# The first half's router layers of a gated cross-attention and mixture-of-experts block in another order, with one scan and one set of logits moved

## The diff under test

1. **The scan of tile 5.** `hits_of(NT - 3)` stood in the last tile's loop after chunk 6; it now stands after the loop, ahead of `hits_of(NT - 2)`. POOL issues the last `gather_pair` ahead of `own_row(NT - 2)` and `first_of(NT - 3)`.
2. **Logits.** In period 4 (T <= 4) PE makes the logits of step u + 1 in step u, ahead of `weigh`. From there on they go round six banks (3, 4, 5, 0, 1, 2), since the maxima no longer use 0 to 2.
3. **The router's layers, first half.** Another `HIDDEN_AT`: block 3's last matmul of layer 1 comes a step later, after the projection L1629, and in layer 2 the HI parts of blocks 0 and 1 both come ahead of block 0's LO part. DVE makes its rows by a table of its own, `LOW_AT`: row 0 in step 2, rows 1 and 2 in step 4 (after `x1` of tile 6), row 3 in step 6 (after the division of tile 7). ACT copies `attT` first in each step.
4. **Unrounded rows, both halves.** For odd k ACT makes `h1_f` by a second activation; DVE makes it for even k only.

```diff
-        HIDDEN_AT = {0: [(1, 0, HI)], 1: [(1, 0, LO), (1, 1, HI), (1, 1, LO), (1, 2, HI), (1, 2, LO)],
-                     2: [(1, 3, HI), (1, 3, LO)], 4: [(2, 0, HI), (2, 0, LO)], 6: [(2, 1, HI), (2, 1, LO)],
-                     8: [(2, 2, HI), (2, 2, LO)]}
+        HIDDEN_AT = {0: [(1, 0, HI)], 1: [(1, 0, LO), (1, 1, HI), (1, 1, LO)], 2: [(1, 2, HI), (1, 2, LO), (1, 3, HI)],
+                     3: [(1, 3, LO)], 4: [(2, 0, HI)], 5: [(2, 1, HI)], 6: [(2, 0, LO)], 7: [(2, 1, LO), (2, 2, HI)],
+                     8: [(2, 2, LO)]}
+        LOW_AT = {2: [0], 4: [1, 2], 6: [3]}
...
             products_of(NT - 2)
             index_of(NT - 2)
+            gather_pair(NT - 1)
+            own_row(NT - 2)
             first_of(NT - 3)
-            own_row(NT - 2)
-            gather_pair(NT - 1)
             first_of(NT - 2)
...
                 act.activation(to, bank(n % 4), ACT.Relu, bias=consts[:, c + k:c + k + 1]).then_inc(done, 1)
+                if layer == 1 and k % 2:
+                    if n >= 2:
+                        act.wait_ge(s_h1l, n - 1)
+                    act.activation(h1_f[:, 1, :], bank(n % 4), ACT.Relu, bias=consts[:, c + k:c + k + 1]
+                                   ).then_inc(s_h1fa, 1)
...
-                    if c == 6 and i >= SEARCHED:
+                    if c == 6 and SEARCHED <= i < NT - 1:
                         hits_of(i - 2)
...
+            hits_of(NT - 3)
             hits_of(NT - 2)
...
+                if k % 2 == 0:
+                    if m >= 2:
+                        dve.wait_ge(s_h1l, m - 1)
+                    c = C_B + E * KH + k
+                    dve.tensor_scalar(h1_f[:, 0, :], bank(m % 4), consts[:, c:c + 1], 0.0, ALU.add, ALU.max
+                                      ).then_inc(s_h1f, 1)
+                    dve.wait_ge(s_h1f, pair_of)
+                else:
+                    dve.wait_ge(s_h1fa, pair_of)
+                dve.tensor_tensor(h1_lo[:, k, :], h1_f[:, k % 2, :], h1_hi[:, k, :].bitcast(F32), ALU.subtract
...
-                            for layer, k in rows_at(s - 1):
-                                if layer == 1:
-                                    low_rows(0, k)
+                            for k in LOW_AT.get(s, ()):
+                                low_rows(0, k)
...
-                    pe.wait_ge(s_h1f, n + 1)
+                    pe.wait_ge(s_h1fa if k % 2 else s_h1f, KH // 2 * half + k // 2 + 1)
...
+                            if period < NQ or T > 4:
+                                logits(u, jobs_at(T, u))
+                            else:
+                                if s == 0:
+                                    pe.wait_ge(s_p1u, len(jobs))
+                                    logits(u, ())
+                                if s + 1 < steps:
+                                    logits(u + 1, ())
                         for v in weighed_at(T, u):
                             weigh(v)
```

More of the change, by code:

```diff
@@ L830, in attention_act @@
                                 act.wait_ge(s_lg, n + 1)
-                                act.activation(probs[u % len(probs)][:, b * HB:(b + 1) * HB, :], bank(logit_banks(T)[n % len(logit_banks(T))]), ACT.Exp,
+                                act.activation(probs[u % len(probs)][:, b * HB:(b + 1) * HB, :], bank(logit_bank(T, n)), ACT.Exp,
                                                scale=SCALE).then_inc(s_ex, 1)
@@ L841, in attention_act @@
                             act.copy(xn_hi[:], bank(4)).then_inc(s_xTs, 1)
-                        if period == NQ + 1 and s == 3:
+                        if period == NQ + 1:
                             for layer, k in rows_at(s - 1):
@@ L1061, in low_rows @@
             def low_rows(half, k):
-                m = KH * half + k
+                m, pair_of = KH * half + k, KH // 2 * half + k // 2 + 1
                 dve.wait_ge(s_h1s, m + 1)
[L1065 to L1070, removed]
-                dve.tensor_tensor(h1_lo[:, k, :], h1_f[:, m % 2, :], h1_hi[:, k, :].bitcast(F32), ALU.subtract
+                if k % 2 == 0:
[8 more added lines that the diff above has]
+                dve.tensor_tensor(h1_lo[:, k, :], h1_f[:, k % 2, :], h1_hi[:, k, :].bitcast(F32), ALU.subtract
                                   ).then_inc(s_h1l, 1)
@@ L1531, in attention_pe @@
                 pe.wait_ge(s_qa, NT)
-                jobs, steps, n = max_jobs(T), NG * T, 0
+                jobs, steps = max_jobs(T), NG * T
                 hu = 2 if T <= 4 else 1
@@ L1576, in max_job, with logits @@
                     last.then_inc(s_p1, 1)
+                def logits(u, take):
+                    q, (g, t) = u // steps, divmod(u % steps, T)
+                    for b in range(GH // HB):
+                        n = u * (GH // HB) + b
+                        if probs_freeing(T, n):
+                            pe.wait_ge(s_ex, probs_freeing(T, n))
+                        for j in range(b * HB, (b + 1) * HB):
+                            col = logit_bank(T, n) * HALF + (j - b * HB) * W
+                            last = pe.matmul(ps[:, col:col + W], k_blk[:, j, t * P:(t + 1) * P],
+                                             q_rows[:, g, q * W:(q + 1) * W], start=True, stop=True)
+                        last.then_inc(s_lg, 1)
+                        for m in (take[(len(take) + 1) // 2:] if b else take[:(len(take) + 1) // 2]):
+                            max_job(m)
                 for m in jobs_at(T, -1):
@@ L1581, in attention_pe @@
                     for s in range(steps):
[L1582 removed]
+                        u = (period - 1) * steps + s
                         if period <= NQ:
[L1585 to L1586 removed]
                             if s == 0:
[L1588 to L1589 removed]
+                                pe.wait_ge(s_nmrow[period - 1], 32)
+                            if u == 0:
                                 pe.wait_ge(s_p1u, len(jobs_at(T, -1)))
[L1591 to L1602 removed]
+                            if period < NQ or T > 4:
[6 more added lines that the diff above has]
+                                    logits(u + 1, ())
                         for v in weighed_at(T, u):
```

31 lines of the change are left out of this document (8 added, 23 removed).

## The computation

```python
qp = ln(x) @ Wq.T
idx = argmax(qp @ ctx.T, -1)            # one of 6404 context rows for each token
mem = ctx[idx]                          # the rows hit: 1024 keys, most of them repeats
mk, mv = split(mem @ Wkv.T)             # 8 + 8 numbers, shared by 16 heads
attn = softmax(heads(qp) @ mk.T / sqrt(8))
x1 = x + tanh(g_xattn) * (heads_joined(attn @ mv) @ Wc.T)
xn = ln(x1)
h1 = relu(xn @ rW1 + rb1)               # router, 512 wide
h2 = relu(h1 @ rW2 + rb2)               # 512 wide
scales = softmax(h2 @ rW3 + rb3)        # 8 experts, the best 2 are taken
out = x1 + tanh(g_ffn) * sum over the 2 experts of scale * expert(xn), capacity 160 per expert
```

## Where the time went without the edit

| what | us |
|---|---|
| median of 3 runs (lowest, highest) | 330.16 (327.82, 330.47) |
| the profiled execution, its own time | 328.57 |
| its span | 326.7 |
| busy: PE, DVE, ACT, POOL | 285.6, 201.8, 155.3, 88.0 |

### One profiled run, no edit

The page is one execution under the profiler, slowest core; times in us unless marked ns, Lnnn a source line. Parts: engine busy times, 40 slices in busy tenths (PEclk is TensorE's granted clock), DMA queues, the critical chain, the costliest instruction groups (busy, mean ns, idle before and its releaser), DMA issues.

```text
span 326.7 us, 5441 instructions
## 1 busy us (share of the span) xinstructions
PE 285.6 (87%) x1821; PEld 220.1 (67%) x1821; DVE 201.8 (62%) x704; ACT 155.3 (48%) x333; POOL 88.0 (27%) x175
## 2 busy tenths in 40 slices
PE   4899998999898687869999898899779989878993
PEld 2688998999786235447767666565556654358993
DVE  4585555665899776988787868221822817634344
ACT  1675454455443015757666666587413220045630
POOL 3874124464655431006400001000006000344000
PEclk9999999999999969999999999799999997799998
DMA  7822555566200000038180000100001000011002
GB/s 218 270 105 98 177 183 190 167 219 218 92 18 17 16 14 14 1 117 307 22 244 0 6 0 3 37 2 2 0 2 38 3 0 0 13 37 22 13 0 66
DMA packets 18460, 24.11 MB, mean 74 GB/s; under 512 B 2120, under 2 KB 14986, under 8 KB 18426
## 3 DMA queue, kind: packets, MB, share of 16 engines
q1 hardware_dynamic: 16836, 20.39, 18.7%
q0 software_dynamic: 1184, 3.14, 4.2%
q10 hardware_dynamic: 406, 0.16, 0.2%
HBM read 12.62 MB, written 10.93 MB: 72 GB/s over the span
## 4 chain that ended last, share of the span: by engine, by line
PE 49%; DVE 23%; DMA 11%; issue 9%; POOL 5%; ACT 3%; DVEq 0%; ACTq 0%; POOLq 0%
PE ps L1542 7%; PE ps L1596 6%; DVE mx L1141 4%; PE ps L1574 4%; DMA kd_blk<-m_rows,chunk_row 3%; PE ps L1716 3%; DMA pair<-in_ctx_dram,at 3%; PE ps L1722 3%; PE ps L1745 2%; PE ps L1488 2%; DVE kv_nat L1132 2%; PE ps L1482 2%; DVE kv_nat L965 2%; PE ps L1483 2%; PE ps L1422 2%
## 5 line engine op out<-in xcount | busy, mean ns | idle before, releaser
L1422 PE MATMUL ps<-shared,q_hi 128*128 128x400 f32 (+1 forms) x128 | 46.6, 364 | 2.7 <-DVE best L965 1.9
L726 ACT ACTIVATE gain<-ps 128x400 f32<-128x400 f32 (+1 forms) x64 | 32.3, 505 | 32.6 <-PE ps L1424 29.9
L1141 DVE TENSOR_REDUCE mx<-ps 128x1 f32<-128x384 f32 x84 | 40.9, 547 | 9.5 <-PE ps L1574 9.4
L1423 PE MATMUL ps<-shared,q_hi 128*128 128x400 f32 (+1 forms) x128 | 44.2, 345 | 0.0
L965 DVE CUSTOM_DVE_ANT_0 kv_nat<-ps,gain 128x400 f32<-128x400 f32 (+1 forms) x64 | 35.6, 570 | 13.7 <-PE ps L1424 11.1
L1424 PE MATMUL ps<-shared,q_lo 128*128 128x400 f32 (+1 forms) x128 | 44.1, 344 | 0.0
L831 ACT ACTIVATE kv_nat<-ps 128x512 f32<-128x512 f32 x72 | 39.3, 601 | 9.3 <-PE ps L1596 8.7
L1596 PE MATMUL ps<-q_rows,k_blk 128*128 128x256 f32 x192 | 40.5, 304 | 2.3 <-DVE mx L1132 1.7
L1596 PEld LDWEIGHTS ps<-q_rows,k_blk 128*128 128x128 f32 x192 | 32.1, 194 | 8.1 <-issue 3.5
L1574 PE MATMUL ps<-k_blk,q_rows 128*128 128x384 f32 x84 | 28.5, 365 | 1.5 <-DVE mx L1141 1.4
L1422 PEld LDWEIGHTS ps<-shared,q_hi 128*128 128x128 f32 x128 | 24.1, 188 | 5.5 <-DVE best L965 3.6
(11 more groups left out here) (313 smaller groups left out, 564.3 us busy)
## 6 DMA issues: line engine op xcount, KB each, us to landing
m_rows<-kv_nat SPq DMA_DIRECT2D x48, 201.0 KB, 2.0
kv_nat<-in_ctx_dram SPq DMA_DIRECT2D x5, 640.0 KB, 9.4
ew_sb<-in_L_ffn_eW_dram SPq DMA_DIRECT2D x1, 2048.0 KB, 10.7
rw_sb<-in_L_ffn_rW_dram SPq DMA_DIRECT2D x1, 1024.0 KB, 5.8
x_sb<-in_x_dram SPq DMA_DIRECT2D x2, 256.0 KB, 3.8
xn_rows<-xn SPq DMA_DIRECT2D x2, 256.0 KB, 2.6
out_dram<-fin SPq DMA_DIRECT2D x4, 128.0 KB, 1.8
rw_sb<-in_L_ffn_rW_dram SPq DMA_DIRECT2D x1, 256.0 KB, 2.8
```

Source lines behind the costliest of these rows:

```text
L726: act.activation(gain[:, m % 3, 0:end - start], ps[:, b:b + end - start], ACT.Relu).then_inc(s_rl, 1)
L1141: dve.tensor_reduce(to, sc, AX.X, ALU.max).then_inc(s_p1u, 1)
L1422: pe.matmul(o, q_h, hi, start=True, stop=False)
L1423: pe.matmul(o, q_h, lo, start=False, stop=False)
```

## A guess before measuring

The bound was taken to change by stretch: DVE ending the search, mostly PE in period 4, PE's waits in period 5. -1.07 - 0.3 - 2.6 = -4.0 us took 330.16 to 326.2, range 323.5 to 329.4.

## Timing with the edit

Run time went down by 1.2%.

The changed kernel takes 323.27 us (median of 4 runs, 322.44 to 325.22); the kernel before, measured again beside it, 329.23 (4 runs, 327.82 to 330.47). The ratio is 0.9875, 95% interval 0.9831 to 0.9919: 1.25% faster, with no change outside the interval.

A forecast was written before the change was run, and what follows sets the result against it.

The forecast's parts named there:

- The sum: Whole kernel: the three terms together, -1.07 - 0.3 - 2.6 = -4.0 us.
- Term A: End of the search: the scans leave DVE's chain and run while the last gather is in flight; -1.07 us.
- Nothing is late next: Behind the last gather: some 0.5 us would be left on both DVE and POOL, so no later operation is delayed.
- Term B: Period 4: logits a step ahead remove ACT's wait for logits, against a later first copy; -0.3 us.
- That idle time is there in the new order too: Period 4: ACT's 0.6 or 0.8 us idle before each round's copy would stay.
- The best bound of B: Period 4: -0.7 us, if all the waits for logits and some of the copies' waits go.
- Term C: Router's layers: the new order removes PE's waits; -2.9 first half, +0.5 second half, -0.2 tiny matmuls, together -2.6 us.
- The way out of the attention costs PE 0.77: Leaving the attention's code: PE's 0.77 us of "issue" would stay as before.
- The rule on relu: Router's layers: by the skill's rule ACT's moved row would cost some 2.2 us, not 0.69, with Term C near zero.
- The first (pauses move): Router's layers: hand-overs each 0.3 us slower give back 1.5 to 2 of 2.9; -2.2, 328.0 us; chance 0.22.
- The second: Search and period 4: gather lands after 3.5 us, first copy's delay stays; -2.6, 327.6 us; chance 0.10.
- The third: PE's clock: half-clock stretches move, deciding from two on; +1.7, 331.9 us, or 333.8 with two long ones; chance 0.08.

The follow-up runs named there:

- e8: The changed kernel with the layers' old order on PE, DVE and ACT put back, ACT's unrounded rows kept; 323.42 us (one run).
- e10: e6 plus POOL's clearing of `kd_blk` held until `diag` is written and ACT's block 2 of layer 2 moved behind the copy of `xn_hi`; 323.12 us.
- e7: The changed kernel with DVE making all unrounded rows again, the new table kept; 323.61 us (one run).
- e9: The changed kernel itself, measured once more beside e10 and e11; 323.74 us, ratio 0.9872 to the kernel before.
- e1: The kernel before with only the later scan of tile 5 and POOL's new order; 327.44 us, ratio 1.0001.
- e6: Changed kernel with period 4's second-step logits behind its first weighing, second-half rows all on DVE, and normalising inside the attention's code, transposes ahead of block 3; 324.25 us.
- e11: e10 with longer fillers, useless matmuls that keep PE busy at the end of the search; 323.61 us, ratio 0.9871.

## Looking back

### Why the prediction was right, point by point

**The sum** was -4.0. The three terms measure -0.55, -0.66 and -2.96, together -4.2, and the ratio says -4.1 of 329. The places of the gain are those that were named. The sizes are less good than the sum: A is 0.52 worse than forecast, B and C are 0.36 better each, and that these errors leave 0.2 is luck. The top of the range is 329.3 by its own sum (330.16 - 0.9), not 329.4.

**Term A**, forecast -1.07, is -0.55. The first half held: `at` comes the length of the scans sooner, the gather took 2.84, and both scans are hidden. The step that failed is "Nothing is late next". I had counted POOL's operations as 1.4 later behind `at` (1.35 measured) and stopped at DVE's use of them. The clearing of `kd_blk` behind them is later by the same amount and now ends 5.56 behind `at` where it ended 4.21 behind it, while `diag` still begins 4.71 behind it. The price is 0.65 on DVE, of which 0.5 reaches the chain through PE's index row and ACT's copy (DVE waits 0.53 for `id_row`).

**Term B**, forecast -0.3, is -0.66. Two steps failed. The first copy is late by 0.72, not 0.47, and the second still by 0.69, where I had the loss gone by then. And "That idle time is there in the new order too" is wrong: before the third and fourth copies it shrinks or goes, and I read this as PE beginning the next weighing sooner with the logits already made. The best bound of B, -0.7, was the right one.

**Term C**, forecast -2.6, is -2.96. Layer 2 starts 0.72 later (forecast 0.7), PE then runs through, with DVE's differences in time, the second half's layer 2 starts 0.60 later behind H1, with 0.46 of waiting (0.5), and 0.17 comes back in the tiny matmuls (0.2). The step that failed is "The way out of the attention costs PE 0.77", which I kept. PE's is hidden now (row 241.22). The runs don't show how; what the rows do show is that in the kernel before it came 4.0 us behind the last matmul that had waited (243.55), and in e8, with 0.36, it came 3.6 behind (238.72), while the changed kernel's PE hasn't waited for 9.2 us there (since 232.00). ACT's way out, which I had not priced at all, costs 0.52 there (the wait at 245.12; 0.34 to 0.80 in the profiles of the same layers), which e10 removes. Together C is 0.36 better than forecast. ACT's rows were not the gain: e7 shows the table alone at -3.29.

**The rule on relu.** By the estimate that the prediction made from the Trainium skill's table (ScalarE: Activation LUTs, section Rules for kernel authors) ACT's row might have cost up to 2.2. ACT's unrounded rows take 0.68 and 0.69 (229.61 and 232.69), so the row of the trace was the right price. Yet undoing the move is 0.33 better, for another reason, and in the second half alone: the row stands in front of `h1_hi` 2 and 3, which PE waits for, while DVE's rows held PE for 0.23 at most without it.

**The rivals.** The first (pauses move) didn't come: PE has no wait at all between 232.00 and 245.12. The second came for A, by another way than its landing, and not for B. The third is half true: the stretches at half clock did move, but none lies between the first layer and the router's logits, and on balance they aren't against the change.

**The profile's 5.7 us.** Beside the 4.2: 1.1 came ahead of part 1. The kernel before waits there for a transfer, which the changed one finds landed:

```profile
51.25 0.09 DVE L950 MATCH_VALUE_LOAD at<-best,kd_blk 128x8 f32 x1 [2.29 <-DMA kd_blk<-m_rows,chunk_row]
```

e9, the same code as the changed kernel, has that wait again (2.3) and writes `at` at 107.31 instead of 104.68. Over all profiles `at` is written at 103.4 to 105.6 where the wait is missing (six kernels) and at 106.0 to 107.3 where it is there (seven), whatever the kernel. So it comes with the wait and not with the change. The rest isn't the change's either, as far as the profiles tell, and it is mostly the clock's: 0.4 and 0.75 more for the changed kernel where its stretches at 121 and 145 lie, 1.33 less at the one of 205 that it hasn't got (6.57 before, 5.24 in e1), 0.36 less behind the tiny matmuls and 0.1 more elsewhere: 4.2 + 1.1 - 0.4 - 0.75 + 1.33 + 0.36 - 0.1 = 5.7.

### What to carry to other kernels

When a chain moves forward, what it moves under matters as much as what it leaves: list the next operation of each engine beside the moved rows, long clears on GpSimd above all, and hold those back until the chain has passed. Before an engine is given another's work to even out a ring, try the order alone; the order of the table gave the gain here, and the even split took a tenth of it back. Follow an edit to the end of the span: three edits that win in their stretches lose 0.8 at the last store. And read a gain of a per cent stretch by stretch between common events: whole times, and one profile's span, held more chance than the parts that were asked for.

### What the runs showed of the hardware that was not expected

- A `tensor_scalar` of 128x128 on DVE took 0.93 us instead of 0.29 beside a clearing of 128x2048 on POOL (1.80), and ended with it; beside the same clearing a `tensor_scalar` of 128x1 kept its 0.15, a reduction its 0.29 and a scan its 1.14.
- Leaving the copy of the attention's code costs an engine time of its own. ACT idles 2.21 to 2.64 there, the last 0.63 or more of them with its input ready. DVE idles 2.71 to 2.83; with the next rows inside the code (e6, e10, e11) it is 1.13, a wait for POOL, so 1.6 to 1.7 are the way out's. PE's 0.77 was seen before and was hidden after. In the changed kernel's trace six packets of the instruction queues lie in the 9 us around it (238 to 247) and three in the 38 us before, so the engines load code there; that this is what they wait for is not shown.
- With e6's edits the last store of the output lands 0.7 to 0.9 later behind DVE's last row (three profiles against ten), with one more packet of an instruction queue beside it.
- A gather issued by POOL soon after that clearing left 0.5 us later than without it (1.00 against 0.50 behind the start of `at`), with POOL idle for 1.12 before; one profile, and the cause is open.
- Which stretches run at half clock differs between executions of the same kernel: 113 to 129 at 0.91 and 0.79 in one profile, 1.00 in the other.
